# A gated delta-rule attention block on eight cores: keys and queries without the rounding to a grid of 2^-75

**Profile.** The page is one execution under the profiler, slowest core; times in us unless marked ns, Lnnn a source line. Parts: engine busy times, 40 slices in busy tenths (PEclk is TensorE's granted clock), DMA queues, the critical chain, the costliest instruction groups (busy, mean ns, idle before and its releaser), DMA issues. The chain is left out here.

```text
span 2267.4 us, 100511 instructions; the slowest of 8 cores (2233.3 to 2267.4 us)
## 1 busy us (share of the span) xinstructions
PE 2060.8 (91%) x40520; PEld 1403.6 (62%) x40520; DVE 1821.6 (80%) x5563; ACT 1686.0 (74%) x5000; POOL 677.4 (30%) x1173
## 2 busy tenths in 40 slices
PE   6989999999999999999899999999998989897888
PEld 3445666666666666666666666666665656665653
DVE  7648989888888888898888888888888888896513
ACT  3378888888888788888878787878788888886211
POOL 4103333332333223333233333233333233331200
PEclk9877899999999798999989898989899999997679
DMA  4000000000000000000000000000000000002001
GB/s 143 1 15 17 3 18 3 18 4 18 3 3 18 3 18 3 19 3 18 3 8 14 3 18 3 19 3 18 3 18 3 18 4 3 3 3 79 3 1 42
DMA packets 15987, 33.90 MB, mean 15 GB/s; under 512 B 2716, under 2 KB 5544, under 8 KB 15144
## 3 DMA queue, kind: packets, MB, share of 16 engines
q1 hardware_dynamic: 15240, 26.17, 3.6%
q10 hardware_dynamic: 288, 1.31, 0.2%
HBM read 25.11 MB, written 2.36 MB: 12 GB/s over the span
## 5 line engine op out<-in xcount | busy, mean ns | idle before, releaser
L837 PE MATMUL h_ps_wide<-yT,wqkv 128*128 128x512 f32 x1152 | 637.8, 678 | 2.9 <-PEq L86 1.9
L1202 ACT ACT_TABLE_LOAD x321 | 411.8, 1283 | 5.6
L770 POOL TENSOR_TENSOR h_del<-h_u,h_del 128x512 f32<-128x512 f32 x64 | 109.1, 1704 | 1014.0 <-DVE h_del L1660 1014.0
L837 PEld LDWEIGHTS h_ps_wide<-yT,wqkv 128*128 128x128 f32 x1152 | 219.5, 213 | 171.7 <-issue 164.7
L1708 DVE TENSOR_SCALAR h_keys<-h_keys 128x512 f32<-128x512 f32 (+2 forms) x640 | 275.3, 453 | 11.6
L1742 DVE TENSOR_TENSOR h_keys<-h_keys,h_decay_up 128x512 f32<-128x512 f32 x384 | 259.6, 676 | 6.9 <-PE h_ps_low L962 1.2
L962 PE MATMUL h_ps_low<-h_keys 128*32 128x16 f32 (+1 forms) x6656 | 157.1, 199 | 26.6 <-ACT h_lower L1365 17.9
L988 PEld LDWEIGHTS h_ps_bt<-h_N,xl 32*32 32x32 f32 x8192 | 97.3, 114 | 120.1 <-issue 61.7
L1550 DVE SCALAR_TENSOR_TENSOR h_keys<-raw,conv_tab,h_keys 128x512 f32<-128x512 f32 x192 | 163.2, 850 | 2.2 <-ACT h_keys L1229 1.9
L1550 DVE SCALAR_TENSOR_TENSOR h_v<-raw,conv_tab,h_v 128x512 f32<-128x512 f32 x192 | 160.6, 836 | 5.4 <-ACT h_v L1229 5.3
L1433 ACT COPY h_w<-h_ps_chain 128x128 f32<-128x128 f32 x256 | 68.1, 266 | 116.5 <-PE h_ps_chain L1075 114.5
(11 more groups left out here) (235 smaller groups left out, 4885.8 us busy)
## 6 DMA issues: line engine op xcount, KB each, us to landing
wqkv<-in_wq SPq DMA_DIRECT2D x16, 256.0 KB, 2.7
wqkv<-in_wk SPq DMA_DIRECT2D x16, 256.0 KB, 3.4
wqkv<-in_wv SPq DMA_DIRECT2D x16, 256.0 KB, 3.9
yT<-in_wo SPq DMA_DIRECT2D x1, 4096.0 KB, 13.5
f_x<-in_x SPq DMA_DIRECT2D x2, 1024.0 KB, 11.6
f_w<-in_ffn_w SPq DMA_DIRECT2D x4, 256.0 KB, 4.3
f_x<-in_x SPq DMA_DIRECT2D x4, 256.0 KB, 7.7
x<-in_x SPq DMA_DIRECT2D x1, 1024.0 KB, 15.3
```

The source lines that it names most:

```text
L837: mm = pe.matmul(out[:, :], M["wqkv"][:, n % 2, x, t * P:(t + 1) * P], M["yT"][:, t, i * TT:(i + 1) * TT], start=(t == 0), stop=(t == sh.k ...
L1202: nc.scalar.preload_act_table_set(name)
```

**Old kernel.**

- median of 3 runs: 2281.08 us (2249.11 to 2315.16)
- the profiled execution: 2269.14 us, span 2267.4 us on the slowest core
- spans of the eight cores: 2233.3 to 2267.4 us
- TensorE (PE) busy: 2060.8 us, 91%
- TensorE weight loads (PEld), beside the products: 1403.6 us, 62%
- VectorE (DVE) busy: 1821.6 us, 80%
- ScalarE (ACT) busy: 1686.0 us, 74%
- GpSimd (POOL) busy: 677.4 us, 30%
- mean granted TensorE clock, slowest core: 0.89 of full speed

**Computes.**

```python
x = x + 0.5 * ffn(layernorm(x))           # weights binarised, 512 x 512
x = x + attn(layernorm(x))
x = x + 0.5 * ffn(layernorm(x))

# attn, for each of 16 heads; q, k, v = silu(causal conv of 4 taps(x @ W.T))
beta, amp = two small MLPs of three statistics of (k @ Wsv.T, v)
g = -exp(A_log) * softplus(k / norm(k) * amp + dt_bias)
qn, kn = q, k scaled to length 1
def step(S, (q_t, k_t, v_t, g_t, b_t)):   # over all 2048 tokens, S is 128 x 128
    S = S * exp(g_t)[..., None]
    delta = (v_t - k_t @ S) * b_t
    S = S + outer(k_t, delta)
    return S, (q_t * 128 ** -0.5) @ S
o = rmsnorm(o) * norm_w * sigmoid(gate(x))
out = o @ Wo.T
```

**Patch.** The constant, the two passes ahead of the first level (`rough_keys`, `rough_queries`) and the pass after each scaling (`on_grid` in `scale_up`) are gone, with their four signals. What waited for them waits for the multiplication itself: `kp`/`qp` (decayed keys and queries) ahead of level 0, `scaled`/`scaled_q` after each level. Orders of work on the engines are otherwise the same. Values below the grid's step are no longer made zero.

```diff
--- before.py
+++ after.py
@@ -36,7 +36,6 @@
 EPS = 1e-6
 LN_EPS = 1e-5
 NORM_EPS = 1e-5
-GRID = 1.5 * 2.0 ** -52
 LEAST_LOGIT = -87.0
 LEAST_BETA = 2.0 ** -125
 
@@ -483,8 +482,6 @@
     pyramid = sig("pyramid", "mix", NL)
     kp = sig("kp", "mix", 1)
     qp = sig("qp", "mix", 1, 0)
-    grid = sig("grid", "mix", 1)
-    grid_q = sig("grid_q", "mix", 1, 0)
     prods = sig("prods", "scores", NL)
     picked = sig("picked", "scores", NB)
     picked5 = sig("picked5", "scores", 1)
@@ -493,8 +490,6 @@
     placed_q = sig("placed_q", "scores", 1, 0)
     scaled = sig("scaled", "scores", NL)
     scaled_q = sig("scaled_q", "scores", NL, 0)
-    normal = sig("normal", "scores", NL)
-    normal_q = sig("normal_q", "scores", NL, 0)
     n_reset = sig("n_reset", "inverse", 1)
     bt = sig("bt", "inverse", NL - 1)
     bt_out = sig("bt_out", "inverse", NL - 1)
@@ -937,15 +932,15 @@
                 i = tile("scores", j)
                 if l == 0:
                     pe.wait_ge(Sm["blanked"], 3)
-                    need(pe, grid, grid.upto(j - 1))
-                    need(pe, grid_q, grid_q.upto(j - 1))
+                    need(pe, kp, kp.upto(j - 1))
+                    need(pe, qp, qp.upto(j - 1))
                     need(pe, picked, picked.upto(j - 1))
                     need(pe, picked5, picked5.upto(j - 1))
                     need(pe, picked6, picked6.upto(j - 1))
                     need(pe, picked_q, picked_q.upto(j - 1))
                 else:
-                    need(pe, normal, normal.at(j, l))
-                    need(pe, normal_q, normal_q.at(j, l) if own("scores", j) else 0)
+                    need(pe, scaled, scaled.at(j, l))
+                    need(pe, scaled_q, scaled_q.at(j, l) if own("scores", j) else 0)
                 if l >= 2:
                     need(pe, picked, picked.at(j, l - 1))
                 out = score_bank("scores", j, l)
@@ -1041,7 +1036,7 @@
                 if not runs("inverse", j):
                     return
                 i = tile("inverse", j)
-                need(pe, normal, normal.upto(j - 1))
+                need(pe, scaled, scaled.upto(j - 1))
                 out = claim(j, "kT")
                 for u in range(NU):
                     mm = pe.transpose(out[:, u * P:(u + 1) * P], plain(i)[:, u * P:(u + 1) * P], M["ident"][:, :])
@@ -1053,8 +1048,8 @@
                     return
                 i = tile("chunks", j)
                 if u == 0:
-                    need(pe, normal, normal.upto(j - 2))
-                    need(pe, normal_q, normal_q.upto(j - 2))
+                    need(pe, scaled, scaled.upto(j - 2))
+                    need(pe, scaled_q, scaled_q.upto(j - 2))
                     need(pe, o_out, o_out.upto(j - 1))
                 need(pe, state, state.at(j, u))
                 if first_chunk(i, u):
@@ -1703,24 +1698,6 @@
                     a = dve.tensor_copy(out[left, :, right], by_chunk(score_bank("scores", j, l)[left, 0, :], 1 << l))
                 a.then_inc(Sm["picked_q"], 1)
 
-            def on_grid(x, signal):
-
-                dve.tensor_scalar(x, x, GRID, GRID, ALU.add, ALU.subtract).then_inc(Sm[signal], 1)
-
-            def rough_keys(j):
-                if not runs("mix", j):
-                    return
-                need(dve, kp, kp.at(j, 1))
-                need(dve, xraw, xraw.at(j, 1))
-                row = key_row(tile("mix", j))
-                on_grid(M["keys"][:, row:row + 2, :], "grid")
-
-            def rough_queries(j):
-                if not runs("mix", j) or not own("mix", j):
-                    return
-                need(dve, qp, qp.at(j, 1))
-                on_grid(decayed_query(), "grid_q")
-
             def scale_up(j, l):
 
                 if not runs("scores", j):
@@ -1729,12 +1706,12 @@
                 need(dve, prods, prods.at(j, l + 1))
                 if l == 0:
                     need(dve, decay, decay.upto(j - 1))
-                    need(dve, grid, grid.upto(j - 1))
-                    need(dve, grid_q, grid_q.upto(j - 1))
+                    need(dve, kp, kp.upto(j - 1))
+                    need(dve, qp, qp.upto(j - 1))
                 else:
                     need(dve, pyramid, pyramid.at(j - 1, l))
-                    need(dve, normal, normal.at(j, l))
-                    need(dve, normal_q, normal_q.at(j, l) if own("scores", j) else 0)
+                    need(dve, scaled, scaled.at(j, l))
+                    need(dve, scaled_q, scaled_q.at(j, l) if own("scores", j) else 0)
                 n, hh = TT >> (l + 1), 1 << l
                 two = block_decay(i, l).rearrange("p (n two) -> p n two", two=2)
                 both = halves("scores", j, l)
@@ -1743,11 +1720,6 @@
                 if own("scores", j):
                     q = pairs(decayed_query(), l)[:, :, 1, :]
                     dve.tensor_tensor(q, q, two[:, :, 0].unsqueeze(2).broadcast_to([P, n, hh]), ALU.mult).then_inc(Sm["scaled_q"], 1)
-                need(dve, scaled, scaled.at(j, l + 1))
-                on_grid(both, "normal")
-                if own("scores", j):
-                    need(dve, scaled_q, scaled_q.at(j, l + 1))
-                    on_grid(q, "normal_q")
 
             def invert(j, l):
 
@@ -1902,10 +1874,8 @@
                 invert(j, 1)
                 right_side(j, 0)
                 turn_inverse(j, 1)
-                rough_queries(j - 1)
                 decayed_keys(j - 1)
                 scale_up(j - 1, 6)
-                rough_keys(j - 1)
                 pick_queries(j - 1, 5)
                 pick_queries(j - 1, 6)
                 conv_tap(j, XQ, 0)
@@ -1920,8 +1890,8 @@
 HEAD_SIGNALS = (
     "proj_q proj_k proj_v raw_q raw_k raw_v conv_q conv_k conv_v silu_q silu_k silu_v q_carry q_carried vhat err hv sq_kk sq_qq sq_qk sq_vv sq_hh sq_ae sq_ee "
     "sums sums_out roots feats v_turn v_out f_turn f_out hid hid_out mlp amp blogit bexp coef "
-    "bc_c bc_a kc xraw relu uabs uexp uln udel ucor splus splused decay pyramid kp qp grid grid_q "
-    "prods picked picked5 picked6 picked_q placed_q scaled scaled_q normal normal_q n_reset bt bt_out corr inv turned placed placed_t t5_out n5_out n6_out "
+    "bc_c bc_a kc xraw relu uabs uexp uln udel ucor splus splused decay pyramid kp qp "
+    "prods picked picked5 picked6 picked_q placed_q scaled scaled_q n_reset bt bt_out corr inv turned placed placed_t t5_out n5_out n6_out "
     "k_turn k_out from_s rhs wps w_out to_s state o_out o_sq fvar froot fscale o_norm gate gtanh gnorm o_turn o_gated "
     "w_loaded0 w_loaded1 g_loaded wo_loaded out_part out_added vec blanked").split()
 
```

**Outcome.** The edit saved 3.1% of the run time.

The median fell from 2273.81 us (4 runs, 2249.11 to 2315.16) to 2200.41 us (4 runs, 2190.65 to 2230.66); the ratio of after to before is 0.9691, 95% interval 0.9625 to 0.9757. The ratio compares only executions in which neither die of the chip ran longer at a lower clock, so it is not the quotient of the medians. The cores' spans in the profiled executions went from 2233.3 to 2267.4 us to 2149.3 to 2188.8 us.

What follows compares the result with a forecast made beforehand. TensorE, busy 1621.66 of 1750 us, was taken to bound the kernel. Waits of about 55 us and clock of some 20 us, together 75 of 2281 us, less some 5 for ScalarE, gave 2211 us (2150 to 2262 in 8 of 10 cases).

Steps and rivals of the forecast that it cites:

- the bound on average: Whole loop: TensorE bounds the slots, busy 1621.66 of 1750 us; VectorE has slack on average, busy 1507.81.
- the way: Around a core's own tile VectorE is busy 7.83 and 7.86 of 8 us while TensorE falls to 5.98 and 5.88.
- priced the passes alike: All slots: the change removes 640 VectorE passes, 275.3 us in all or 4.3 us a job.
- the size of the waits: TensorE's waits: 39 of 58 us ended by VectorE and 8 of 16.2 by ScalarE go; about 55 us over the loop.
- the size of the clock: TensorE's slow stretches: about 157 us of full-speed time lost; if they follow idling, a seventh fewer gives some 20 us.
- 75 less 5: Whole kernel: waits and clock together give 75 us, less some 5 us for waits that ScalarE takes over.
- The way to the other side: TensorE's waits: ScalarE or matmuls release them anyway, denser work moves slow stretches onto more products; 2300 us, no separate chance.

**Why the prediction was right in its sum and wrong in its terms.**

**Right: the bound on average, and the way.** A slot is one job's step through the kernel's pipeline, and a head has four. The forecast was that TensorE bounds the kernel, that VectorE's slack on average hides a backlog around the core's own tile, and that the change works through it: 2211 us forecast, 2200.41 us measured, ratio 0.9691 (0.9625 to 0.9757). The main cause of the measured gain: in one slot of four, the one in which the own tile is scored, VectorE was busy 30.97 of 32.64 us, and with the passes gone that slot is 28.35 us, which is 4.29 of the 5.14 us saved per head. Ten of the removed passes stand there ahead of the state's update (levels 0 to 4, keys and queries) and occupy VectorE for 4.1 us: four pairs of some 0.62 us and a last pair of 1.68. Most of that was hidden from TensorE, which waited 1.60 us. The slot's 4.29 us are, by TensorE's time, 1.95 us less of idling and 2.45 us less of clock loss. In that slot VectorE is as much the bound as TensorE: with every pass kept and TensorE's clock held up by added products, the slot still took 30.76 us, with VectorE busy for 29.63 of them. Leaving out the passes of the own tile alone, 16 of 40, gave a ratio of 0.9656 (0.9595 to 0.9716), the whole gain; leaving out only the other 24 gave 0.9923 (0.9897 to 0.9948).

**Not foreseen: a collision.** The forecast priced the passes alike, at their mean. The one over the queries' 256 columns directly ahead of the state took 1.35 us in 14 of 16 heads, beside a GpSimd product, where the same pass elsewhere took 0.29 us. That is 1.06 us more of VectorE's time at the place where TensorE waited 1.60 us for it. No run removed this pass alone, so its share of the wait and of the gain stays open.

**Right, and now shown: time, not values and not dependence.** With passes that add and subtract zero, so that the products read unrounded values, the ratio was 0.9998 (0.9970 to 1.0025). With as many passes on a table that no product reads, it was 1.0084 (1.0022 to 1.0146). What was shown is VectorE's occupied time there, the collision included. The Trainium skill, "TensorE: Matmul & The Clock Gate" (Part 1, Seeing it yourself), says that the chip's peak-current limit depends on the data. The run with zero added shows no such effect of the small values, but it is a weak test of it, as no core of it spent any time at the limit's clock of 0.81.

**Wrong: the size of the waits.** The forecast took two thirds off the two waits that VectorE ended, before the token sums and before the state's reading (58 us from 300 to 2050 us), 8 us off a wait ended by ScalarE, and scaled that to 55 us of the whole. TensorE's idle time fell by 20.3 us on the median core (203.4 to 183.1 us). The three waits moved quite differently, and a fourth appeared (core 0, 300 to 2050 us):

```
                                    before    after
state's reading, on VectorE          27.7       1.1
token sums, on VectorE               30.5      24.3
level 0 products, on ScalarE         16.2      20.8
level 0 products, on VectorE's
  copies of the query scores          1.8      14.9
```

Two thirds of a sum was no reading of either part. The state's update stands right behind the scaling of a level in the overloaded slot, so it lost all its delay. The token sums come in another slot, where VectorE had only the 8 passes of an ordinary tile to lose; with these kept and the own tile's dropped their wait stayed at 32.1 us on core 2, and with the own tile's kept and these dropped it was 25.1 us. The new wait was hidden before: TensorE reached those products through a stretch at 1.2 GHz, so the copies were done in time. One run bears this out: in the kernel before, with its idle time ahead of the state's reading filled by products that nobody reads, the same wait came up, 17.9 us, with all passes still there.

**Wrong: the size of the clock.** The forecast gave it 20 us, as a seventh of the loss. It is the larger part: TensorE did the same 40520 products in 66 us less on the median core. Its time at half clock fell from 431 to 313 us, 59 us of full-speed time; its time at 0.81 fell from 128 to 28 us, worth 19 us, which no run ties to the change. Two kernels that spent no time at 0.81, one with all passes adding zero and one without the own tile's passes, differ by 61 us of busy time. The step that failed is the proportion. The slow stretches are not spread over TensorE's idle time; they follow particular waits. Behind 103 of the 128 waits for the state (16 heads, eight cores) the granted clock was 0.50, for some 10 us in most of them. With that wait gone its stretch is gone. The run that kept every pass and put 1.50 us of useless products into that wait shows it by itself: clock loss in the slot 0.84 us instead of 3.24, time at half clock 355 us instead of 431, ratio 0.9895 (0.9795 to 0.9995) with more work done. It shows as well that the clock alone is not the gain: the slot and the one behind it became 0.49 us shorter a head, against 4.07 us with the passes gone. The Trainium skill, "TensorE: Matmul & The Clock Gate", Part 1, says that activity of TensorE releases the throttle and idling brings it back; by that rule the filled wait should keep the clock up, and the trace agrees (1.00 behind it).

**Why 2211 us came out near all the same.** 55 us of waits were forecast and 20 measured, 20 us of clock and some 66 measured: 75 less 5 against 87 on the median core. The ratio puts the gain at some 70 us of 2273.81; part of the 87 is the 0.81 level of the one trace. That an error of 35 us down and one of 46 us up nearly cancel was luck. The forecast tied the clock to TensorE's idling, which held, but not in the proportion of a seventh that it assumed.

**The way to the other side.** That denser work would only move the slow stretches was true in part. Some of them now start behind the new wait for the query scores: the slot behind the own one still loses 2.45 us to the clock (3.20 before) and did not get shorter (29.17 to 29.39 us). So a part was given back, not the whole. Filling that wait in the kernel after brought the time at half clock from 313 to 265 us. What this is worth in time stays open: 514 us of the median core were at 0.81 in that run, and no interval could be had.

**What to carry to other kernels.**

Read the load of an engine that is off the critical path slot by slot, not over the kernel: 80% on average was 95% in one slot of four, and the work taken out there was worth nearly all of the gain (the own tile's 16 passes of a head gave a ratio of 0.9656, the other 24 gave 0.9923). When a wait of TensorE is priced, look at the stretch at half clock that follows it, and then for what only that stretch hid: another engine's load, or waits further on. Here a stretch removed without taking work from VectorE gave 0.49 us of 4.07. Price an instruction by its length at its place and not by its group's mean: one pass took 1.35 us where its like took 0.29. A pipeline's wait that cannot be removed may be slightly cheaper filled than empty (ratio 0.9895, 0.9795 to 0.9995).

**What the runs showed of the hardware that was not expected.**

A single wait of 1.6 us, in a slot where TensorE idled 4.29 of 32.64 us in all, was followed in 103 of 128 cases by time at 1.2 GHz, mostly about 10 us, which is some 5 us of full-speed time, three times the wait itself. Filled with 1.50 us of products that nobody reads, the wait was followed by a clock of 1.00, and the kernel was about 1% shorter (0.9795 to 0.9995).

A VectorE pass over 256 columns (TENSOR_SCALAR, 0.29 us) took 1.35 us in each of the 112 cases in which GpSimd worked on `h_x` beside it, and ended some 0.15 us behind GpSimd's instruction. The cause was not tried.

On one of the two chips of the experiments TensorE stood at a granted clock of 0.81 for 494 us (the passes on a table) and 514 us (the products added to the kernel after) of the median core's span, where it was 0 us in the four experiments on the other; the kernel before took 2301.17 us there, against 2264.00 us. The cores went into it by pairs and not by dies: 279 and 281 us on cores 0 and 1, 558 and 561 on 2 and 3, 430 and 409 on 4 and 5, 801 and 830 on 6 and 7.
